# LoRA-A mixing interleaved with the third convolution, condition rows loaded first, variance normalisation moved to the first gate

### What does this kernel compute?

```python
def reference(...):
    # layer 0: grouped convolution with a condition row, then a LoRA projection
    h = conv(x, weight, groups=4, taps=9) + (c @ c_weight.T)[:, :, None] + bias[:, None]
    A_eff = einsum('bn,nri->bri', gate, lora_A)          # 16 LoRAs mixed for each of 8 groups of samples
    B_eff = einsum('bn,nor->bor', gate, lora_B)
    x = x + h @ kernel + b + (h @ A_eff.T) @ B_eff.T + (h @ A_s.T) @ B_s.T
    # layer 1: kernel-mixed 1x1 convolution, then a routed memory with a gate
    z = einsum('boi,bih->boh', att @ W, x) + (att @ bias_k)[:, :, None]   # att: softmax of a small MLP of c
    query = z @ Wq.T;  scores = (query @ Wr.T) @ (keys @ Wr.T).T / sqrt(48) + log_rel
    w = softmax(query . keys / 8 + log_rel, over the 8 best scores)
    aux = (w @ values) @ Wvd.T @ Wvu.T
    log_var = log1p(var(z))
    u = clip(0.5 * log_var / (mean(log_var) + 1e-6) + 2.5 * sigmoid(gelu(z @ Wu1.T + bu1) @ Wu2.T + bu2), 0, 5)
    g = sigmoid(gate_w1 * clip((u - 0.5) / 1.5, 0, 1) + gate_bias);  g = where(g < 0.05, 0, g)
    return x + z + g * aux
```

### What was edited?

Prologue, SyncE: the condition rows are read back directly after they are written, ahead of the LoRA-A, key and router loads; all four stores of mixed rows are issued one after the other at sample 1. TensorE: the 16 mixing pieces no longer stand before and after convolution 2; they stand between the matmul triples of its groups 1 (pieces 0 to 3), 2 (4 to 7) and 3 (8 to 15, two after each triple). ScalarE and VectorE take all 16 pieces at sample 1, ahead of the splitting of sample 1, which moves to sample 2; VectorE forms the first pair's sums before the pieces. The splitting of the shared LoRA rows moves to the end of sample 0. Last stage: the logarithm moves from before the first sample to between its gelu and its softmax, and `settle` from before the first choice to before the first gate.

```diff
     MIDS = ((1, 0, 12), (2, 4, 16), (0, 0, 8), (3, 8, 16))
+    TURN = {1: 0, 2: 1, 0: 2, 3: 3}
     MID_AT = {3: 0, 1: 1, 2: 2, 0: 3}
...
     def sync(sp):
+        def load_crow(k):
+            sp.dma_start(crow_bc[k % 2][:, :, :],
+                         scr["crow"][2 * k:2 * (k + 1), :].unsqueeze(0).to_broadcast([P, 2, C])
+                         ).then_inc(crow_in[k % 2], 16)
+
         sp.wait_ge(zeroed, 1)
...
         sp.dma_start(scr["crow"], crow[:, :]).then_inc(crow_st, 16)
+        sp.wait_ge(crow_st, 16)
+        load_crow(0)
+        load_crow(1)
         sp.dma_start(ash[:, :, :], a["laS"].rearrange("(m q) r -> m q r", q=KC)).then_inc(ash_in, 16)
...
         sp.dma_start(wr[:, :], a["wr"]).then_inc(rk_in, 16)
-        sp.wait_ge(crow_st, 16)
-
-        def load_crow(k):
-            sp.dma_start(crow_bc[k % 2][:, :, :],
-                         scr["crow"][2 * k:2 * (k + 1), :].unsqueeze(0).to_broadcast([P, 2, C])
-                         ).then_inc(crow_in[k % 2], 16)
-
         def store_la(t):
...
-        load_crow(0)
-        load_crow(1)
         for n in range(N):
...
                 load_crow((n + 3) // 2)
-            if n in (1, 2):
-                store_la(2 * n - 2)
-                store_la(2 * n - 1)
+            if n == 1:
+                for t in range(KC // LQ):
+                    store_la(t)
             if n == 2:
...
                                   start=(s == 1 and lhs is xh and rhs is Th), stop=False, skip_group_check=True)
+                    if n == 2 and g:
+                        for kc in range(KC):
+                            if min(kc // 4 + 1, 3) == g and (kc % 4 if g < 3 else (kc - 8) // 2) == TURN[s]:
+                                mix_a(kc)
                 pe.matmul(out[:, 0:P], x[:, g, 0:P], T[:, g, 8:12, :].rearrange("p d o -> p (d o)"),
...
-        def mix_a(t):
-            for kc in range(8 * t, 8 * (t + 1)):
-                if kc >= 2:
-                    pe.wait_ge(fa_lo, kc - 1)
-                for j in range(NJ):
-                    mm = pe.matmul(ps[6 + kc % 2][:, j * NG:(j + 1) * NG], loraA[:, j, kc, :], G[:, :],
-                                   start=True, stop=True)
-                mm.then_inc(fa_mm, 1)
+        def mix_a(kc):
+            if kc >= 2:
+                pe.wait_ge(fa_lo, kc - 1)
+            for j in range(NJ):
+                mm = pe.matmul(ps[6 + kc % 2][:, j * NG:(j + 1) * NG], loraA[:, j, kc, :], G[:, :],
+                               start=True, stop=True)
+            mm.then_inc(fa_mm, 1)
...
         pe.wait_ge(la_src, 16 * NJ)
-        mix_a(0)
         conv(2)
-        mix_a(1)
         pe.wait_ge(rk_ok, 1)
...
         act.activation(h1[:, :], ps[6][:, 0:N], ACT.Gelu, bias=b0[:, 0:1]).then_inc(mlp_act, 1)
-        act.wait_ge(ash_in, 16)
-        act.activation(la[:, :, 2 * R:3 * R], ash[:, :, :], ACT.Copy).then_inc(w_hi, 1)
         for n in range(N):
...
                 act.activation(h2[:, :], ps[4][:, 0:N], ACT.Gelu, bias=b1[:, 0:1]).then_inc(mlp_act, 1)
+            if n == 1:
+                a_high(0)
+                a_high(1)
             if n == 2:
-                a_high(1)
                 act.wait_ge(soft, 3)
                 act.activation(ex[:, :], lg[:, :], ACT.Exp, bias=nmx[:, 0:1]).then_inc(soft_act, 1)
-            if n < N - 2:
+            if n == 2:
+                c_high(1)
+            if n < N - 2 and n != 1:
                 c_high(n)
-            if n == 1:
-                a_high(0)
+            if n == 0:
+                act.wait_ge(ash_in, 16)
+                act.activation(la[:, :, 2 * R:3 * R], ash[:, :, :], ACT.Copy).then_inc(w_hi, 1)
             if n == 3:
...
                           mask[:, :].unsqueeze(1).to_broadcast([P, B, R8]), ALU.mult).then_inc(G_ok, 1)
-        dve.wait_ge(w_hi, 2)
-        dve.tensor_tensor(la[:, :, 3 * R:4 * R], ash[:, :, :], la[:, :, 2 * R:3 * R].bitcast(F32), ALU.subtract).then_inc(w_lo, 1)
         for n in range(N):
...
                     x_low(n + 1, g)
+            if n == 1:
+                pair_sums(0)
+                a_low(0)
+                a_low(1)
             if n == 2:
...
                 dve.tensor_copy(rko[:, :], ps[4][0:RD, :]).then_inc(rk_ok, 1)
-                a_low(1)
                 dve.wait_ge(rk_mm, 2)
                 dve.tensor_copy(mko[:, :], ps[4][0:BOT, :]).then_inc(rk_ok, 1)
+            if n == 2:
+                c_low(1)
             if n < N - 2:
-                c_low(n)
-                if n % 2:
+                if n != 1:
+                    c_low(n)
+                if n % 2 and n > 1:
                     pair_sums(n // 2)
...
                 first_kernel(2 * (n - N + 3) + 1)
-            if n == 1:
-                a_low(0)
+            if n == 0:
+                dve.wait_ge(w_hi, 2)
+                dve.tensor_tensor(la[:, :, 3 * R:4 * R], ash[:, :, :], la[:, :, 2 * R:3 * R].bitcast(F32),
+                                  ALU.subtract).then_inc(w_lo, 1)
             if n == 2:
...
                 high_of(act, n + 1, 2)
+            if first:
+                act.wait_ge(var_ok, N)
+                act.activation(logv[:, :], mv[:, :, 1], ACT.Ln, bias=1.0, accum_out=lsum[:, :]).then_inc(log_ok, 1)
             numerators(n)
...
-        act.wait_ge(var_ok, N)
-        act.activation(logv[:, :], mv[:, :, 1], ACT.Ln, bias=1.0, accum_out=lsum[:, :]).then_inc(log_ok, 1)
         act.wait_ge(small_in, 16 * SMALL)
...
-        def choose(n):
+        def choose(n, first):
...
             dve.wait_ge(step, done + 3)
-            dve.tensor_scalar(g[3][:, :], nv[:, bass.ds(n, 1)], 1.0, None, ALU.mult).then_inc(gst, 1)
+            if not first:
+                dve.tensor_scalar(g[3][:, :], nv[:, bass.ds(n, 1)], 1.0, None, ALU.mult).then_inc(gst, 1)
             dve.match_replace(rest[:, :], top[:, :], sc[:, :], FAR).then_inc(step, 1)
...
                 low_of(dve, n + 1, 1)
-            if first:
-                settle()
-            choose(n)
+            choose(n, first)
             if not last:
...
             learn(n)
+            if first:
+                settle()
+                dve.tensor_scalar(g[3][:, :], nv[:, 0:1], 1.0, None, ALU.mult).then_inc(gst, 1)
             gate(n)
```

### Where does the old version spend its time?

One profiled execution on the slowest core, in us unless ns is written; L12 is line 12 of the kernel. 1 busy time (PEld: TensorE's weight loads), 2 busy tenths in 40 slices (PEclk: granted clock), 3 DMA queues, 4 the chain that ended last, 5 costly groups with the idle time before them and its releaser, 6 DMA issues.

```text
span 2552.1 us, 36636 instructions
## 1 busy us (share of the span) xinstructions
PE 2456.6 (96%) x13455; PEld 2146.5 (84%) x13455; DVE 1858.3 (73%) x2763; ACT 1063.6 (42%) x1477; POOL 531.8 (21%) x880
## 2 busy tenths in 40 slices
PE   5899999999999999999999999999989999999998
PEld 5779999878778888878888888888878999999997
DVE  4366999866776877777868768668677666776766
ACT  2233444443443534544534434444453443434443
POOL 0010444243544544542002011011020000000000
PEclk8789999999999999999999999999999999999999
DMA  5787999886887987977769678777673344444443
GB/s 199 227 275 272 356 376 382 309 278 236 280 291 247 322 298 240 321 261 261 275 225 304 243 231 293 255 230 280 206 269 143 148 161 168 161 151 148 167 162 115
DMA packets 194248, 623.11 MB, mean 244 GB/s; under 512 B 27176, under 2 KB 37904, under 8 KB 180272
## 3 DMA queue, kind: packets, MB, share of 16 engines
q1 hardware_dynamic: 139248, 412.35, 46.6%
q0 software_dynamic: 41056, 142.03, 16.5%
q10 hardware_dynamic: 13824, 67.12, 6.5%
HBM read 434.33 MB, written 186.55 MB: 243 GB/s over the span
## 4 chain that ended last, share of the span: by engine, by line
PE 81%; DMA 9%; DVE 6%; POOL 2%; ACT 1%; issue 1%; SPq 0%; ACTq 0%; DVEq 0%; POOLq 0%
PE bank L1243 41%; PE bank L1417 15%; PE bank L375 6%; PE bank L1472 4%; PE bank L1202 3%; DMA fr_xb<-in_xph 3%; PE bank L1213 2%; PE bank L1404 2%; DMA proj_ar<-scr_ca 2%; PE bank L357 1%; PE bank L1462 1%; DMA scr_kt<-proj_tq 1%; DVE fr_xl L559 1%; PE bank L1443 1%; PE bank L387 1%
## 5 line engine op out<-in xcount | busy, mean ns | idle before, releaser
L1243 PE MATMUL bank<-kh,proj_ah 128*128 128x512 f32 x1072 | 422.6, 394 | 2.7 <-DVE kl L1082 2.6
L1243 PE MATMUL bank<-kh,proj_al 128*128 128x512 f32 x1072 | 419.8, 392 | 0.0
L1243 PE MATMUL bank<-kl,proj_ah 128*128 128x512 f32 x1072 | 419.5, 391 | 0.0
L1417 PE MATMUL bank<-wts,att_zh 128*128 128x288 f32 x2048 | 365.7, 301 | 5.8 <-DVE att_zl L1608 3.0
L1417 PEld LDWEIGHTS bank<-wts,att_zh 128*128 128x128 f32 x2048 | 302.8, 190 | 9.4 <-issue 3.4
L1243 PE MATMUL bank<-kh,ah 128*128 128x512 f32 x720 | 283.0, 393 | 6.4 <-DVE kl L1082 6.4
L1243 PE MATMUL bank<-kh,al 128*128 128x512 f32 x720 | 282.6, 392 | 0.0
L1243 PE MATMUL bank<-kl,ah 128*128 128x512 f32 x720 | 281.4, 391 | 0.0
L1082 DVE TENSOR_TENSOR kl<-kr,kh 128x1024 fp32r<-128x1024 f32 x220 | 271.4, 1240 | 4.7 <-ACT kh L999 4.5
L999 ACT ACTIVATE kh<-kr 128x1024 fp32r<-128x1024 f32 x220 | 224.8, 1046 | 57.5 <-DMA kr<-scr_kt 33.6
L1243 PEld LDWEIGHTS bank<-kh,proj_ah 128*128 128x128 f32 x1072 | 201.6, 188 | 48.0 <-DVE kl L1082 4.4
(11 more groups left out here) (248 smaller groups left out, 4932.9 us busy)
## 6 DMA issues: line engine op xcount, KB each, us to landing
proj_ar<-scr_ca SPq DMA_DIRECT2D x134, 512.0 KB, 5.8
kr<-scr_kt SPq DMA_DIRECT2D x124, 512.0 KB, 7.1
kr<-in_kernel SPq DMA_DIRECT2D x92, 512.0 KB, 5.4
ar<-scr_ca SPq DMA_DIRECT2D x88, 512.0 KB, 5.3
fr_xb<-in_xph SPq DMA_DIRECT2D x32, 1024.0 KB, 9.1
scr_ca<-fr_sums SPq DMA_DIRECT2D x16, 2048.0 KB, 13.2
scr_z<-proj_zo ACTq DMA_DIRECT2D x64, 512.0 KB, 5.0
att_yz<-scr_yz POOLq DMA_DIRECT2D x32, 1024.0 KB, 5.1
```

Source lines behind the costliest of these rows:

```text
L1243: mm = pe.matmul(out[:, :], lhs[s % NSLOT][:, kc, :], rhs[f % 2][:, kc, :], start=(ph in (0, 4, 5) and kc == 0 and lhs is a_hi_t and rhs i ...
L1417: mm = pe.matmul(u_ps[h][:, 0:HW], lhs[:, k, :], wts[:, k, w, h * HW:(h + 1) * HW], start=(k == 0 and lhs is zh and w == 0), stop=(k == KC ...
```

### What were the times without the change?

| | |
|---|---|
| Time, median of 3 runs | 2548.42 us |
| Profiled execution: its own time / its span | 2553.81 us / 2552.1 us |
| TensorE busy | 2456.6 us (96%) |
| VectorE / ScalarE / GpSimd busy | 1858.3 us (73%) / 1063.6 us (42%) / 531.8 us (21%) |
| Mean DMA rate | 244 GB/s |
| Chain that ended last: PE / DMA / DVE / POOL | 81% / 9% / 6% / 2% |
| Mean granted TensorE clock | 0.978 |

### What happened to the run time?

Change in run time: -1.2%.

The changed kernel takes 2517.27 us (median of 4 runs, 2515.04 to 2520.83) against 2547.09 us for the kernel before in the same comparison: ratio 0.9879, 95% interval 0.9863 to 0.9895, or 29.8 us less.

A forecast was written before the change was run, and what follows sets the result against it. The prediction took the first 104 us as a chain of waits, and the last stage as held by the all-reduce; 14 us at the first LoRA product plus 11 us there gave 25 us less: 2524 us, range 2511 to 2538.

The forecast's parts named there:

- The condition rows save 7 us: Prologue: with the condition rows first, convolution 1 starts near 24.5 and ends near 35 us, 7 us less.
- Sixteen pieces at 1.0 to 1.7 us: Convolution 2: each mixing piece costs between 1.0 us (matmuls alone) and 1.7 us (round trip through ScalarE and VectorE).
- Five microseconds of waiting for the store buffers: Convolution 2: some 5 us of waiting for the two store buffers, within an end at 66 to 71 us.
- Eight microseconds in which VectorE's evictions hold the router product: After convolution 2: its evictions follow the mixing on VectorE, about 8 us before router product and convolution 3 can start.
- The stores land meanwhile: Prologue: the stores of mixed rows have landed by the time convolution 3 ends, near 90 us.
- Fourteen microseconds at the first LoRA product: End of the prologue: the first LoRA product begins about 14 us earlier than at 103.78 us.
- Ten to eleven microseconds in the last stage: Last stage: with the all-reduce wait moved to the gate, expansion starts near 1920 instead of 1931, 10 to 11 us less.
- The way to the other side: 280 to 420 us absorbs the prologue gain, later logarithm delays the all-reduce: about 2547 us; chance of within 0.2% 0.06.
- the forecast 12: Router product and convolution 3: the product starts near 78 us and convolution 3 ends near 90 us.

The follow-up runs named there:

- another kernel with the same prologue: The changed kernel with the logarithm and the normalisation of the variance put back before the first choice: 2529.34 us, ratio 0.9915.

### Why was the prediction right?

The main cause of the 29.8 us has two places. About 22 us come from the prologue (convolution 4 starts at 93.84 us instead of 115.97; in another kernel with the same prologue at 95.69) and 9 to 10 us from the last stage, where the wait for the all-reduce now runs beside TensorE's work. In the prologue two things are needed together: the mixing done inside convolution 2, without long idling and for the most part at full clock, and its stores issued ahead of 4 MB of other transfers. With the pieces in one block ahead of the convolution the first LoRA product began 12.1 us later than with the change; with two of the four stores put back behind the other transfers, 10.9 us later. What the moved work of VectorE and ScalarE (the splitting of sample 1 and of the shared LoRA rows, the first pair's sums) is worth by itself was not tested.

- **The condition rows save 7 us: right where it was measured, wrong as a term of the sum.** Convolution 1 ended near 34.9 instead of 42.1 us. But convolution 2 then waited for the load of its own sample, until 39.02 us, and the third mixing piece for VectorE's sums until 47.42. With the rows alone put back to the end of the queue the product began 1.64 us later and the ratio stayed at 0.988; with the rows alone moved forward in the old kernel the ratio was 0.9991 (0.9978 to 1.0004). The term that failed is the 7 us; at most 2 to 3 us of it reach the first LoRA product.
- **Sixteen pieces at 1.0 to 1.7 us, the 1.7 being the round trip through ScalarE and VectorE: the sizes are real, the reason was wrong.** The 1.7 us are matmuls at half clock: in the old blocks TensorE was busy for 10.50 of 10.50 us (51.35 to 61.85) at a granted clock of 0.50, and in one block ahead of convolution 2 for 24.07 of 24.10 us. Inside the convolution the same matmuls ran at a granted 1.00, 0.84 us a piece. What the interleaving hides is mostly the clock's price and the idling ahead of the third piece, hardly a round trip: at full clock a block alone ran at 1.01 us a piece, 0.17 us more than inside the convolution. Not all of the clock's price reaches the LoRA product either: with all pieces in one block inside convolution 2, six of them at half clock, the convolution ended 7 us later but the product began only 2.3 us later, since VectorE caught up meanwhile.
- **Five microseconds of waiting for the store buffers: none came.** No wait of a piece for a buffer is in the chain after the change; convolution 2 ended at 65.4 us, just below the forecast 66 to 71. The forecast's own terms (a start near 35 us, 10.7 us of convolution, sixteen pieces at 1.0 to 1.7 us, 5 us of waiting) add up to 67 to 78 us, so its upper end was too low for them. Where the pieces stood in one block inside the convolution, the wait was 1.38 us.
- **Eight microseconds in which VectorE's evictions hold the router product: 6.25.** The product began at 71.64 instead of the forecast 78 us, and convolution 3 ended near 84.6 instead of 90. This is a cost that the change brings, and it remains in it.
- **The stores land meanwhile: right, by 2 us.** The forecast took it for a matter of course; it is a cause of its own. All stores were down by 82.59 us, for a product at 84.57, because the last was issued at 66.44 us, ahead of the next sample's load, the sums and the convolution rows; it still took 16.1 us to land. Before, the last two stood behind those transfers, and TensorE waited 4.97 us; with the mixing 6 us faster and the order left, it waited 12.02 us.
- **Fourteen microseconds at the first LoRA product: 19.2, and 22.1 behind it.** The product, which followed a wait before, ran mostly at half clock (6.76 us at a granted 0.55); directly behind convolution 3 it took 3.85. These 2.9 us were not in the sum.
- **Ten to eleven microseconds in the last stage, by moving the wait for the all-reduce behind TensorE's work: right.** With the logarithm and the variance put back alone the kernel was 9.2 us slower by the ratios, give or take 8, and a wait of TensorE of 8.16 us returned. From the first `heads` matmul to the first expansion the traces of the three kernels with the wait ahead of the choice took 53.1 us on average, those of the five with it ahead of the gate 42.6, which is 10.5 us less. In the changed kernel the all-reduce ended at 1883.95 us and VectorE asked for it at 1888.47, so it holds nobody there; the margin is not always that wide (with the pieces in one block inside convolution 2 VectorE waited 0.47 us for it).
- **The way to the other side did not happen.** It had the DMA-filled stretch from 280 to 420 us absorb the gain of the prologue and the later logarithm delay the all-reduce. The stretch was as full as before (a DMA share of 1.01 after, 1.00 before), yet the last convolution started 24.4 us earlier, and about 19 us earlier in the other kernel with the same prologue. The all-reduce began 6.69 us after GpSimd's last store, as before (6.87).

The forecast of 2524 us was 6.7 us too high. The gain was 4.8 us larger than forecast (29.8 instead of 25); the rest is the kernel before, which came out 1.3 us faster in this comparison than its time on record, and rounding. In the traces the router product came 6.4 us earlier than forecast (78 - 71.64), it and convolution 3 took 0.9 us longer than the forecast 12, and the LoRA product's clock was worth 2.9 us that were not counted. These make 8.4 us, more than the 4.8 that were measured, but the measured gain is only known to about 4 us either way. That convolution 2 ended close to the forecast was partly luck: it started some 4 us later than the sum had it, and the buffer waits that never came and pieces near or below their lower bound made up for it.

### What carries over to other kernels?

Before a chain of small matmuls is called latency-bound, look at the busy time and the granted clock of that stretch: a full TensorE at 0.50 has no round trip to hide. What helped here was to put the work among matmuls that already ran at full clock. And when one stage is made faster, look at what it hands to a DMA queue: here two stores behind 4 MB of other transfers took back 10.9 of the 19.2 us gained at the first LoRA product. A wait that many steps have to pass, such as a reduction over all samples, belongs directly in front of its first real user.

### What did the runs show of the hardware?

- TensorE can work without gaps and stay at the lower clock: with the sixteen mixing pieces in one block ahead of convolution 2, the block ran 24.1 us without gaps at a granted 0.50 (1.2 GHz), while the convolution that followed it was back at full clock after its first group (3.31 us for the wide matmuls of the first group, 1.96 to 1.76 in those behind it). The Trainium skill, "TensorE: Matmul & The Clock Gate", part 1, says that the throttled state is the default and that activity releases it; for this block the trace does not agree with the second half, for the convolution behind it the trace agrees.
- The same kind of block behind a stretch at full clock was granted 1.00 twice (six pieces in 6.07 us where only the condition rows were moved in the old kernel; eight in 8.11 us with the block inside convolution 2) and 0.52 twice (six pieces in 10.06 us in the kernel before; six in 10.09 us behind those eight, after a wait of 1.38 us). What decides between the two was not found.
- Issuing a transfer can itself take long behind some 4 MB in the same queue: 9.74 us (two stores put back) and 10.14 us (old kernel with only the condition rows moved) for one issue that otherwise takes 0.6 us, and all that SyncE has to issue behind it waits too.
- The same store can take four times as long to land: of the four stores of mixed rows in the changed kernel the median landed 4.4 us after its issue and the last 16.1 us, in a stretch with a DMA share near 1.
- The all-reduce over the partitions spent 6.87 us before and 6.69 us after in time that shows no instruction, ahead of 0.40 us of work; over all eight kernels this time was 6.53 to 7.50 us. The Trainium skill, "GPSIMD Engine Reference", section 2.1, gives approximately 6 us for the first call of a freshly loaded kernel, without a visible instruction; the trace's gap is of that size, though no run here shows what fills it.
